# A graph-attention layer: softmax weights normalised before the product, with denominators on VectorE instead of TensorE

**Trace summary.** One profiled execution on the slowest core, in us unless ns is written; L12 is line 12 of the kernel. 1 busy time (PEld: TensorE's weight loads), 2 busy tenths in 40 slices (PEclk: granted clock), 3 DMA queues, 4 the chain that ended last, 5 costly groups with the idle time before them and its releaser, 6 DMA issues.

```text
span 2275.6 us, 43639 instructions
## 1 busy us (share of the span) xinstructions
PE 2214.4 (97%) x15920; PEld 1119.4 (49%) x15920; DVE 1681.5 (74%) x3119; ACT 1163.9 (51%) x1841; POOL 372.0 (16%) x266
## 2 busy tenths in 40 slices
PE   5999999999999999999999999999999999999999
PEld 2555454544445444454545544454444544545554
DVE  6778767777677776777877778777777777777774
ACT  4555545455554555454554546555455544555453
POOL 0211112111122111121111211112111112111121
PEclk9999999999999999999999999999999999999999
DMA  3211112112122021221112211112111122111211
GB/s 102 75 47 47 66 67 75 61 34 70 62 75 71 25 70 62 75 75 43 52 62 70 75 53 42 66 66 75 62 39 65 61 75 74 47 49 61 71 38 38
DMA packets 57928, 138.98 MB, mean 61 GB/s; under 512 B 7776, under 2 KB 7776, under 8 KB 57696
## 3 DMA queue, kind: packets, MB, share of 16 engines
q1 hardware_dynamic: 57696, 135.82, 17.1%
HBM read 68.69 MB, written 67.11 MB: 60 GB/s over the span
## 4 chain that ended last, share of the span: by engine, by line
PE 91%; DVE 4%; issue 3%; ACT 1%; DMA 0%; SPq 0%; DVEq 0%; ACTq 0%; POOLq 0%; POOL 0%
PE acc L291 18%; PE acc L292 18%; PE acc L293 18%; PE vps L273 10%; PE vps L275 10%; PE vps L274 10%; PE small L303 4%; PE small L249 2%; PE r_ps L310 1%; DVE p L617 1%; PE b_ps L263 1%; DMA xs<-in_adj_dram 0%; DVE stats L524 0%; ACT leak L392 0%; DVE a_ps L606 0%
## 5 line engine op out<-in xcount | busy, mean ns | idle before, releaser
L291 PE MATMUL acc<-p_hi,v_hi 128*128 128x512 f16 x2048 | 776.7, 379 | 3.5 <-DVE p_lo L623 3.2
L292 PE MATMUL acc<-p_lo,v_hi 128*128 128x512 f16 x2048 | 776.8, 379 | 0.0
L293 PE MATMUL acc<-p_hi,v_lo 128*128 128x512 f16 x2048 | 776.6, 379 | 0.0
L731 POOL TENSOR_TENSOR res<-res,xs 128x512 f32<-128x512 f32 x256 | 366.4, 1431 | 1882.2 <-ACT res L411 1882.2
L411 ACT ACTIVATE res<-normed,bias_o,unscale_o 128x512 f32<-128x512 f32 x256 | 208.5, 814 | 494.9 <-DVE normed L650 494.9
L273 PE MATMUL vps<-wmT_hi,h_hi 128*128 128x512 f16 x1024 | 388.8, 380 | 1.8 <-DVE v_lo L636 1.8
L617 DVE SCALAR_TENSOR_TENSOR p<-a_ps,A_col,leak 128x512 f32<-128x512 f32 x512 | 359.9, 746 | 40.5 <-ACT leak L392 40.5
L274 PE MATMUL vps<-wmT_lo,h_hi 128*128 128x512 f16 x1024 | 388.6, 379 | 0.0
L275 PE MATMUL vps<-wmT_hi,h_lo 128*128 128x512 f16 x1024 | 388.6, 379 | 0.0
L623 DVE SCALAR_TENSOR_TENSOR p_lo<-p,p_hi 128x512 f16<-128x512 f32 x512 | 333.1, 694 | 0.5 <-ACT p_hi L400 0.4
L400 ACT ACTIVATE p_hi<-p 128x512 f16<-128x512 f32 x512 | 305.0, 627 | 53.1 <-DVE p L617 52.2
(11 more groups left out here) (70 smaller groups left out, 1566.0 us busy)
## 6 DMA issues: line engine op xcount, KB each, us to landing
xs<-in_x_dram SPq DMA_DIRECT2D x128, 512.0 KB, 3.8
out_dram<-res SPq DMA_DIRECT2D x256, 256.0 KB, 2.2
xs<-in_adj_dram SPq DMA_DIRECT2D x1, 1024.0 KB, 10.4
res<-in_L_gnn_wq_dram SPq DMA_DIRECT2D x1, 256.0 KB, 6.8
res<-in_L_gnn_wk_dram SPq DMA_DIRECT2D x1, 256.0 KB, 7.5
wqk_col<-in_L_gnn_wq_dram SPq DMA_DIRECT2D x1, 2.0 KB, 7.3
wqk_col<-in_L_gnn_wk_dram SPq DMA_DIRECT2D x1, 2.0 KB, 7.4
bias_o<-in_L_gnn_bm_dram SPq DMA_DIRECT2D x1, 2.0 KB, 7.6
```

The source lines that it names most:

```text
L291: pe.matmul(ps[:, :], v_hi[:, nt, cols], p_hi[:, hf, nt, :], start=(nt == 0), stop=False)
L292: pe.matmul(ps[:, :], v_hi[:, nt, cols], p_lo[:, hf, nt, :], start=False, stop=False)
L293: mm = pe.matmul(ps[:, :], v_lo[:, nt, cols], p_hi[:, hf, nt, :], start=False, stop=(nt == NT - 1))
L731: pool.tensor_tensor(res[:, k, :], res[:, k, :], xs[:, b[1], ot, hf * HALF:(hf + 1) * HALF], ALU.add).then_inc(s_add, 1)
```

**Old kernel.**

| quantity | value |
|---|---|
| median of 3 runs | 2275.55 us (2274.05 to 2276.47) |
| the profiled execution's own time, its span | 2277.32 us, 2275.6 us |
| TensorE busy | 2214.4 us (97%) |
| VectorE busy | 1681.5 us (74%) |
| ScalarE busy | 1163.9 us (51%) |
| GpSimd busy | 372.0 us (16%) |
| DMA traffic | 138.98 MB, mean 61 GB/s |
| TensorE waiting for the reciprocal (rcol, L642) | 24.1 us in 13 waits, the longest 2.2 us |
| granted TensorE clock, mean | 0.998 |

**Computes.**

```python
# per batch; h, q, k, att, agg in float32
h = max(layernorm(x, axis=-1), 0)
q = wq . h          # 1024
k = wk . h          # 1024
scores = leaky(q[None, :] + k[:, None], slope 0.01)   # row m, column n
att = softmax(scores, axis=-1)
agg = h @ att.T     # 512 x 1024
out = x + relu(wm @ agg + bm[:, None])
```

**Modification.** Two rows that hold the exponentials of q for all nodes are written to DRAM and loaded back as a broadcast to all partitions; VectorE sums max(ratio[m] A[n], B[n]) along the free axis, in two parts of 512, and so has the denominators of a batch before any weight is made. Their reciprocals, and the product with the ratio, go through DRAM a second time and come back as rows a[m], b[m] on all partitions. The weights are then formed normalised, in a ring of three PSUM banks (leaky branch by a ScalarE Copy with a scale). The spreads, the denominator matmuls, the multiplication of each unit's result and the copy of the spread reciprocal are gone. h of a batch is made two batches ahead, its full-precision form on ScalarE; x has one buffer and is loaded a second time, into the output tiles, for the residual. P_SCALE also moves into unscale_o. The functions spread_z, denominator, spread_reciprocal, copy_reciprocal, a_of, log_ab, reciprocal, normalised, h_full and h_rest of the kernel before are removed, and their bodies are left out of the diff.

```diff
-        xs = sb("xs", [P, 2, CT, N])
+        xs = sb("xs", [P, CT, N])
...
-        p32 = sb("p32", [P, 4, HALF])
-        leak32 = sb("leak32", [P, 4, HALF])
-        rden = sb("rden", [P, 2, HALF])
-        normed = sb("normed", [P, 2, HALF])
+        ab_row = sb("ab_row", [P, 2, N])
+        den_row = sb("den_row", [P, 2, N])
+        den_out = sb("den_out", [P, N])
+        y = sb("y", [P, 2, HALF])
...
+        ring = [bank(f"p_ring{i}") for i in range(RING)]
...
+            def load_residual(b, k):
+                wait(sp, s_st[k], cnt(b, 16, 0))
+                sp.dma_start(res[:, k, :], tile_of(x, b, k)).then_inc(s_xr[k], 16)
...
+            def write_den_rows(b):
+                sp.wait_ge(s_exp, cnt(b, 2, 1))
+                with nc.allow_non_contiguous_dma(reason="8 floats per partition and row"):
+                    sp.dma_start(den_dram.rearrange("r p t -> p r t"), cols[:, b[1], 0:2, :]).then_inc(s_dw, 16)
+            def load_den_rows(b):
+                sp.wait_ge(s_dw, cnt(b, 16, 16))
+                sp.dma_start(den_row[:, :, :].rearrange("p r n -> p (r n)"),
+                             den_dram.rearrange("r p t -> (r p t)").partition_broadcast(P)).then_inc(s_dr, 16)
+            def write_ab_rows(b):
+                sp.wait_ge(s_dn, cnt(b, D_OPS, D_OPS))
+                with nc.allow_non_contiguous_dma(reason="2048 floats into node order"):
+                    sp.dma_start(ab_dram.rearrange("r t p -> p r t"), ab_col[:, :, :]).then_inc(s_aw, 16)
+            def load_ab_rows(b):
+                sp.wait_ge(s_aw, cnt(b, 16, 16))
+                sp.dma_start(ab_row[:, :, :].rearrange("p r n -> p (r n)"),
+                             ab_dram.rearrange("r t p -> (r t p)").partition_broadcast(P)).then_inc(s_ar, 16)
...
+            def period(b, one, two, three):
+                store(b, 0)
+                for k in range(1, U):
                     store(b, k)
-                    if load and k >= OT:
-                        load_x(nxt(b, 2), k - OT)
-            period((0, 0), True)
-            period((0, 1), True)
-            with sp.Fori(1, PAIRS) as i:
-                period((i, 0), True)
-                period((i, 1), True)
-            period((PAIRS, 0), False)
-            period((PAIRS, 1), False)
+                    if one:
+                        load_residual(nxt(b), k - 1)
+                        if k == 3:
+                            write_ab_rows(nxt(b))
+                        if k == 4:
+                            load_ab_rows(nxt(b))
+                    if three and k == 6:
+                        for c in range(CT):
+                            load_x(nxt(b, 3), c)
+                if one:
+                    load_residual(nxt(b), U - 1)
+                if two:
+                    write_den_rows(nxt(b, 2))
+                    load_den_rows(nxt(b, 2))
...
-                wait(pe, s_nm[k % 2], cnt(b, U // 2, k // 2))
-                ps, cols = acc[k % 2], slice(ot * P, (ot + 1) * P)
+                wait(pe, s_y[k % 2], cnt(b, U // 2, k // 2))
...
-            def period(b, more):
-                unit(b, 0, {1: lambda: spread_z(b, 1)})
-                denominator(b, 0)
-                unit(b, 1, {3: lambda: spread_reciprocal(b, 0)})
-                unit(b, 2)
-                unit(b, 3)
-                unit(b, OT)
-                denominator(b, 1)
-                unit(b, OT + 1, {3: lambda: spread_reciprocal(b, 1)})
-                unit(b, OT + 2)
-                if more:
-                    project_qk(nxt(b))
-                unit(b, OT + 3, {4: lambda: spread_qmax(nxt(b))} if more else None)
-                if more:
-                    spread_z(nxt(b), 0)
-                    v_tiles(nxt(b))
+                        if two and nt == 2:
+                            project_qk(nxt(b, 2))
+                        if two and nt == 5:
+                            spread_qmax(nxt(b, 2))
+                        v_tile(nxt(b), nt)
...
+                act.activation(h_hi[:, b[1], ct, :], xs[:, ct, :], ACT.Relu, bias=shift,
+                               scale=scale).then_inc(s_hhi, 1)
+                wait(act, s_hlo, cnt(b, CT, ct - 1))
+                act.activation(h32[:, ct % 2, :], xs[:, ct, :], ACT.Relu, bias=shift,
+                               scale=scale).then_inc(s_h32, 1)
...
             def exponentials(b):
-                act.wait_ge(s_qc, cnt(b, Q_OPS, 8))
-                act.activation(A_col[:, :], log_A[:, :], ACT.Exp).then_inc(s_exp, 1)
-            def a_of(b, hf):
-                act.wait_ge(s_cl, cnt(b, 4, 2 * hf + 1))
-                act.activation(a_ps[:, :], a_ps[:, :], ACT.Exp).then_inc(s_a, 1)
+                act.wait_ge(s_qc, cnt(b, Q_OPS, Q_OPS))
+                act.activation(cols[:, b[1], 0:2, :], logs[:, 0:2, :], ACT.Exp).then_inc(s_exp, 1)
+                act.activation(cols[:, b[1], 2, :], logs[:, 2, :], ACT.Exp, scale=1.0 - LEAK).then_inc(s_exp, 1)
             def leak(b, t):
                 hf, nt = divmod(t, NT)
-                if nt == 0:
-                    act.wait_ge(s_cl, cnt(b, 4, 2 * hf + 2))
-                    act.wait_ge(s_qc, cnt(b, Q_OPS, 9))
-                wait(act, s_p, cnt(b, G, t - 3))
-                act.activation(leak32[:, t % 4, :], b_ps[:, :], ACT.Exp,
-                               bias=log_B[:, nt:nt + 1]).then_inc(s_lk, 1)
+                if t == 0:
+                    act.wait_ge(s_ar, cnt(b, 16, 16))
+                    act.wait_ge(s_exp, cnt(b, 2, 1))
+                wait(act, s_plo, cnt(b, G, t - RING + 1 if t >= RING else 0))
+                act.activation(ring[t % RING][:, :], ab_row[:, 1, hf * HALF:(hf + 1) * HALF], ACT.Copy,
+                               scale=cols[:, b[1], 1, nt:nt + 1]).then_inc(s_lk, 1)
...
-                act.activation(p_hi[:, hf, nt, :], p32[:, t % 4, :], ACT.Copy, scale=P_SCALE).then_inc(s_phi, 1)
+                act.activation(p_hi[:, hf, nt, :], ring[t % RING][:, :], ACT.Copy, scale=P_SCALE).then_inc(s_phi, 1)
...
-                act.wait_ge(s_nm[k % 2], cnt(b, U // 2, k // 2 + 1))
-                wait(act, s_st[k], cnt(b, 16, 0))
-                act.activation(res[:, k, :], normed[:, k % 2, :], ACT.Relu, bias=bias_o[:, ot:ot + 1],
+                act.wait_ge(s_acc, cnt(b, U, k + 1))
+                wait(act, s_add, cnt(b, U, k - 1))
+                act.activation(y[:, k % 2, :], acc[k % 2][:, :], ACT.Relu, bias=bias_o[:, ot:ot + 1],
                                scale=unscale_o[:, ot:ot + 1]).then_inc(s_y[k % 2], 1)
...
+            def v_slots(b, two):
+                leak(b, 0)
+                leak(b, 1)
+                for nt in range(NT):
+                    v_upper(b, nt)
+                    p_upper(b, nt)
+                    if nt < NT - 2:
+                        leak(b, nt + 2)
+                    if two and nt == 5:
+                        exponentials(nxt(b))
...
+                leak(b, NT)
+                leak(b, NT + 1)
+                for nt in range(NT):
+                    p_upper(b, NT + nt)
+                    if nt < NT - 2:
+                        leak(b, NT + nt + 2)
+                    if nt == 2:
+                        relu(b, 0)
+                    if nt == 4:
+                        relu(b, 1)
+                    if nt == 6:
+                        relu(b, 2)
                 relu(b, 3)
-                if more:
-                    normalise(nxt(b), 0)
-                    normalise(nxt(b), 1)
-                copy_reciprocal(b, 1)
-                if more:
-                    normalise(nxt(b), 2)
-                    normalise(nxt(b), 3)
                 relu(b, 4)
+                if two:
+                    normalise(nxt(b, 2), 0)
                 relu(b, 5)
+                if two:
+                    normalise(nxt(b, 2), 1)
+                    normalise(nxt(b, 2), 2)
                 relu(b, 6)
-                if more:
-                    exponentials(nxt(b))
-                    v_slots(nxt(b), lambda: relu(b, 7))
-                else:
-                    relu(b, 7)
+                if two:
+                    normalise(nxt(b, 2), 3)
+                relu(b, 7)
+                if one:
+                    v_slots(nxt(b), two)
...
+            def h_lower(b, ct):
+                dve.wait_ge(s_hhi, cnt(b, CT, ct + 1))
+                dve.wait_ge(s_h32, cnt(b, CT, ct + 1))
+                dve.tensor_tensor(h_lo[:, b[1], ct, :], h32[:, ct % 2, :], h_hi[:, b[1], ct, :],
+                                  ALU.subtract).then_inc(s_hlo, 1)
...
+                dve.tensor_scalar(logs[:, 0, :], qk[:, 0, :], qmax[:, 0:1], None, ALU.subtract).then_inc(s_qc, 1)
+                dve.tensor_scalar(logs[:, 1, :], qk[:, 0, :], qmax[:, 0:1], LEAK, ALU.subtract,
+                                  ALU.mult).then_inc(s_qc, 1)
+                dve.tensor_scalar(logs[:, 2, :], qk[:, 1, :], qmax[:, 0:1], RATIO_CAP, ALU.add,
```

(264 more changed lines are left out.)

176 lines of the change are left out of this document (37 added, 139 removed).

**Effect.** The edit saved 6.2% of the run time.

The changed kernel takes 2132.74 us (median of 4 runs, 2132.22 to 2136.65) against 2275.97 us (4 runs, 2274.05 to 2276.47): ratio 0.9376, 95% interval 0.936 to 0.9392, or 143 us less. The profiled execution spans 2130.5 us at a mean granted clock of 0.994.

A forecast was written before the change was run, and what follows sets the result against it. TensorE, busy for 97% of the span, was taken to bound the kernel. 2276 - 181 (work and waits removed) + 80 (path through DRAM) + 20 (prologue) = 2195 us; predicted 2190 us, range 2125 to 2255.

The forecast's parts named there:

- 4.9 us a batch: On TensorE: denominator matmuls (3.16 us) and z and reciprocal spreads (1.76 us) go, 157 us less over 32 batches.
- VectorE has room: On VectorE: 11 us of denominator passes replace 11.5 us per batch; it stays near 53 to 57 us, under TensorE's 64.
- The waits at the reciprocal: On TensorE: its waits for the reciprocal, 24 us in all, go with the change.
- The path through DRAM: Write and 1 MB broadcast before the denominators: VectorE waits about 3 us, TensorE loses 2 to 3 us per batch, 80 in all.
- the forecast's way to a slower kernel: Broadcast competing with doubled traffic takes 10 to 12 us, TensorE loses 6 us per batch, about 2300 us; slower given 0.10.
- The start: In the prologue: first weights wait for two DRAM round trips and unit 0 goes at VectorE's pace, about 20 us more.
- 2276 - 181 + 80 + 20: Whole kernel: time before, less 157 us of TensorE work and 24 of waits, plus DRAM path and prologue: 2195 us.

**Why the direction and the range held, and where the forecast was 57 us too high.**

**Main cause.** Away from the loop's edge (every second batch, where the engines' loops over pairs of batches go round) TensorE issues matmuls without a gap in both kernels, so the time is what stands in its queue. The change takes from each batch 3.16 us of denominator matmuls and 1.76 us of spreads, and a batch away from the loop's edge went from 68.81 to 63.87 us, -4.94 us. That is -153 us over 31 batches; the whole span fell by 145. With the denominator matmuls alone put back such a batch took 3.20 us longer, and the kernel 95 us. The forecast had 4.9 us a batch for this, and the step was right, to 0.02 us. The spreads were not put back by themselves: their 1.76 us are read from the two traces.

**VectorE has room.** The forecast let 16 denominator passes a batch (11 us) replace 11.5 us of other work. They take 376.3 / 32 = 11.8 us; VectorE is busy 51 us of a 64 us batch (1646.2 / 32). Right.

**The waits at the reciprocal, sized at 24 us and taken as gone.** This step failed in its reading. By the trace of the kernel before they weren't a cost of the reciprocal: they are where a stop of VectorE at its loop's edge (2.1 to 2.7 us, once in two batches) reached TensorE. The kernel before as it stands was not run without the stop; with its denominators left out it was, and there the long batches went. The stop is still in the changed kernel, and now reaches TensorE through the ReLU of unit 0, 17.8 us in 14 waits. The long batches cost 34.5 us above the short ones before (about 2 us of it behind one fall of the granted clock) and 20.7 after, so 14 us were gained, not 24. With VectorE's loop written out in the changed kernel all steady batches took 63.87 us and the kernel 2113.1 us.

**The path through DRAM, sized at 80 us.** The forecast had the rows for the denominators land 3 us late in every batch, at 2 to 3 us of TensorE's time. This is the term that missed: in a steady batch the path costs TensorE nothing. The forecast extrapolated from a 256 KB store in 2.2 us and a 512 KB load in 3.8 us to about 7 us for the 1 MB broadcast; its median is 4.6 us, and the small write ahead of it takes 1.6, not 2. Near 1113 us the write is issued at 1113.47 and the load at 1115.05, and the rows land at 1119.29; the denominators would be wanted at about 1120.2 without VectorE's stop and start at 1122.25 with it. Over the steady batches without a stop the rows land 0.1 to 0.7 us before they are used; with VectorE's loop written out, 0.2 to 0.7 us in all of them. ScalarE waits now and then for the rows of the second trip (15 us in 13 batches), and no short batch is longer for it. Nor did the forecast's way to a slower kernel come, a broadcast of 10 to 12 us.

The size alone does not give the time of a load. The a and b rows are as large a broadcast, issued among other loads and stores, and take 5.0 to 8.5 us (median 6.8); at the start, with no other transfer just ahead of it, the same load took 4.16 us. The two points of the extrapolation were a bad pair for a like reason: the loads of x are issued in fours, one right behind the other, and the stores one at a time. The Trainium skill, page "DMA: Bandwidth & Descriptors", section "Anatomy of one DMA — SWDGE (gpsimd) path", gives a fixed 2.0 us and bytes over 436 GB/s for another issuing path; by that an estimate for 1 MB is 4.4 us. The denominator rows agree with it, with 4.6 us; the a and b rows, with 6.8, do not.

With the broadcast made twice VectorE waited 3.2 us a batch for the rows and the kernel took 2278.9 us, slower than before the change. So the chain (late rows, late weights, late ReLU, TensorE waits) was right, and the arrival was off, by about 3 us. The price of that chain was sized too low, too: 2 to 3 us a batch for rows 3 us late, where 4.6 were measured, 1.5 of them because the granted clock fell behind TensorE's wait.

**The start, sized at 20 us.** The first matmul of unit 0 comes at 80.8 us instead of 56.4, +24.4. The chain of waits after shows why (start us, us, what):

```profile
60.28 10.71 DMA ab_rows<-ab_col
...
71.01 4.16 DMA ab_row<-ab_rows
```

15 us are the second trip through DRAM. The first lower half of the weights is ready at 78.1 us, and unit 0 starts 2.6 us later, as the next batch's spread of its maximum stands ahead of it in TensorE's queue and waits for VectorE. The forecast had unit 0 go at VectorE's pace. Its first 14 matmuls are 0.43 us apart because the granted clock stands at 0.50, the lower level (1.2 GHz), until 86.5 us, after a stretch from 55.6 to 80.5 us in which TensorE did little but one qk projection; behind them the gaps for weights are small (0.1 us). This is read from the trace; no run took it away, and some 7 of the 24 us I can't place.

**Sum.** 2276 - 181 + 80 + 20 was given as 2195 and rounded to 2190. With the measured terms, 153 off the batches, 2 off the first batch's units, 14 off the loop's edge, 1 off the tail and 24 on the start, it is 2130, the span. The DRAM term was 80 us too high. The waits at the reciprocal (10 us less gained than forecast) and the start (4 us more paid) hide a part of that miss. That the range held without the DRAM term owes something to luck: 2133 lies 8 us inside its lower edge of 2125.

**How much needs the new order.** With denominators, reciprocals and their spreads simply left out of the old kernel, TensorE's list is 4.04 us a batch shorter (129 us), yet the time fell by 82 us, to 2193.7: VectorE's multiplication of unit 0 stands behind the weights, and TensorE waited 61 us for it. Letting ScalarE's ReLU read the bank instead gave 2205.4 us, as that too stands behind them: a batch away from the loop's edge gained 0.50 us, one at the edge lost more. With the multiplication kept and VectorE's loop written out it was 2150.5 us, at 66.0 us a batch. The 2.1 us between that and the 63.87 of the changed kernel are 0.88 us of z spreads, 1.07 us of waits, and 0.2 us that I can't place. What exactly in the new order removes the 1.07 us (no log passes ahead of the second half's weights, the place of the first ReLU, or two batches in flight) wasn't separated.

**What to carry to other kernels.**

Where the matmul engine runs without gaps, each microsecond of side work taken off it is worth its full length, but only if the engines that free its PSUM banks keep up (here 129 us of matmuls left out of the old order gave 82); look where the first freeing instruction of a stage stands in its queue. A small wait that comes once per loop turn can come from the loop's edge of a helper engine, and not from the instruction that it is booked on: compare batches inside and at the edge. Before sizing a round trip through DRAM, compare when the data can land with when it is first wanted; here 0.1 to 0.7 us were to spare, and rows for which VectorE waited 3.2 us a batch took back the whole gain of 143 us.

**What the runs showed of the hardware.**

- VectorE stops for 2.1 to 2.7 us where its loop goes round, in the kernels before and after (up to 3.8 us with the denominator matmuls put back). Written out, the stops are gone: 20 us of 2133.
- Two writes of 8 KB to DRAM differ much: the denominator rows (32-byte runs) land in 1.6 us, the ab rows (4-byte elements in node order) took 10.7 us at the start, and 11.9 us in the median with VectorE's loop written out.
- Two broadcasts of 1 MB differ as well: 4.2 to 4.8 us for the denominator rows, 4.2 to 8.5 us for the a and b rows, which are issued among other transfers.
- With the broadcast made twice, a wait of TensorE of 3.3 us is followed by seven matmuls at 0.43 us; in the changed kernel, with waits of 1.2 to 1.5 us, the granted clock stays at 1.00. The Trainium skill, page "TensorE: Matmul & The Clock Gate", section "Loop structure matters more than you think", says that long waits between matmuls leave the engine to run cold; the doubled load agrees.
- The length of the wait does not settle it alone. With the broadcast made twice the granted clock fell behind each of the waits of 2.9 us and more. With the denominators left out of the old kernel, 13 waits of 3.4 to 3.7 us were followed by such a fall in eight cases and by none in five. In the kernel before it fell once, behind a wait of 2.2 us.
- A pass with a sum is two instructions in the trace: 0.74 us and a read of the accumulator of 0.08 us. In the queue such passes still follow each other every 0.67 us.
